# Two wide attentions: scores and attend placed next to each other on TensorE, and the pieces of the late cross-attention in another order

**Profiler page.** One profiled execution on the slowest core, in us unless ns is written; L12 is line 12 of the kernel. 1 busy time (PEld: TensorE's weight loads), 2 busy tenths in 40 slices (PEclk: granted clock), 3 DMA queues, 4 the chain that ended last, 5 costly groups with the idle time before them and its releaser, 6 DMA issues. The chain is left out here.

```text
span 2454.3 us, 90009 instructions
## 1 busy us (share of the span) xinstructions
PE 2187.9 (89%) x33039; PEld 1804.0 (74%) x33039; DVE 1887.2 (77%) x5289; ACT 1510.1 (62%) x3973; POOL 1202.0 (49%) x1151
## 2 busy tenths in 40 slices
PE   8999999987777762439999799998999999999998
PEld 7888888875555541228888588886888888888886
DVE  3888888867999986987777567775777777787785
ACT  0666666657777767538888588885444444444443
POOL 0333333327777763019999689994223232232232
PEclk8999999998999995759999899999999999999999
DMA  5000000001111100010000000000000000000000
GB/s 122 3 0 0 0 0 0 0 4 32 31 29 30 31 17 1 1 34 2 0 0 0 1 2 0 0 0 4 9 12 14 11 11 13 11 11 13 11 12 15
DMA packets 66159, 29.86 MB, mean 12 GB/s; under 512 B 19139, under 2 KB 65542, under 8 KB 66054
## 3 DMA queue, kind: packets, MB, share of 16 engines
q1 hardware_dynamic: 62642, 27.26, 4.1%
q10 hardware_dynamic: 3412, 1.19, 0.2%
HBM read 20.04 MB, written 8.39 MB: 12 GB/s over the span
## 5 line engine op out<-in xcount | busy, mean ns | idle before, releaser
L706 POOL TENSOR_TENSOR sa_sc<-sa_sc,sa_rs 128x1024 f32<-128x1024 f32 x64 | 122.0, 1905 | 317.7 <-DVE sa_rs L682 317.7
L1867 POOL TENSOR_TENSOR lo_qk_r<-lo_qk_ms,w_neg_half 128x20 f32<-128x20 f32 x64 | 227.1, 3548 | 22.3 <-DVE lo_qk_ms L1789 22.2
L1867 POOL TENSOR_TENSOR gl_qk_r<-gl_qk_ms,w_neg_half 128x20 f32<-128x20 f32 x64 | 226.3, 3536 | 14.4 <-DVE gl_qk_ms L1789 14.1
L486 POOL TENSOR_TENSOR xan_ve<-xan_mv,w_eps_ln 128x1 f32<-128x1 f32 x64 | 12.2, 191 | 399.8 <-DVE xan_mv L480 399.8
L889 ACT ACTIVATE xan_xT<-xa_misc 128x128 f32<-128x128 f32 x64 | 17.8, 278 | 297.9 <-PE xa_misc L789 267.3
L1012 POOL TENSOR_TENSOR xa_sc<-xa_sc,xa_rs 128x1024 f32<-128x1024 f32 x64 | 121.8, 1903 | 113.3 <-DVE xa_rs L972 113.3
L818 PEld LDWEIGHTS xa_qs<-xan_xT,late_x_wq 128*128 128x128 f32 x1024 | 119.9, 193 | 53.3 <-issue 53.3
L558 PE MATMUL sa_qs<-san_xT,w_a_wq 128*128 128x128 f32 x1024 | 132.2, 284 | 2.6 <-DVE sa_sc L668 2.2
L818 PE MATMUL xa_qs<-xan_xT,late_x_wq 128*128 128x128 f32 x1024 | 132.1, 282 | 0.6 <-DVE xa_sc L963 0.6
L829 PE MATMUL xa_pp<-xa_cT,late_x_wk 128*128 128x128 f32 x1024 | 131.1, 281 | 0.0
L926 ACT ACTIVATE xa_oT<-xa_oo 128x512 f32<-128x512 f32 x128 | 69.5, 594 | 97.5 <-PE xa_oo L865 97.5
(11 more groups left out here) (325 smaller groups left out, 6809.4 us busy)
## 6 DMA issues: line engine op xcount, KB each, us to landing
w_x<-in_x_dram SPq DMA_DIRECT2D x8, 512.0 KB, 7.6
ca_cx<-in_ctx_dram SPq DMA_DIRECT2D x64, 64.0 KB, 1.8
ctxT_kept<-ca_xcT SPq DMA_DIRECT2D x64, 64.0 KB, 1.6
xa_cT<-ctxT_kept SPq DMA_DIRECT2D x64, 64.0 KB, 1.8
out_dram<-xa_out SPq DMA_DIRECT2D x64, 64.0 KB, 1.6
ca_mask<-in_mask_BxSxS_ff_dram SPq DMA_DIRECT2D x64, 32.0 KB, 1.7
w_a_wq<-in_L_attn_Wq_dram SPq DMA_DIRECT2D x1, 512.0 KB
w_a_wo<-in_L_attn_Wout_dram SPq DMA_DIRECT2D x1, 512.0 KB
```

The lines of the kernel that those rows point to most:

```text
L706: pool.tensor_tensor(v, v, bcast(rs[:, s, :], 2, S), ALU.mult).then_inc(prob_done, 1)
L1867: pool.tensor_tensor(qk_r[:, s, :], qk_ms[:, s, :], k["neg_half"][:, 0:NQK], ALU.pow).then_inc(sg["qk_r"], 1)
```

**Starting point.**

| | before |
|---|---|
| time, median of 3 runs | 2451.22 us (2450.56 to 2454.05) |
| span of the profiled execution | 2454.3 us |
| TensorE matmul busy over the span | 2187.9 us (89%) |
| VectorE, ScalarE, GpSimd busy | 1887.2, 1510.1, 1202.0 us |
| one step of the self-attention, from scores to scores (302.87 to 310.33 us) | 7.46 us |
| one step of the cross-attention, from scores to scores (2107.40 to 2118.87 us) | 11.47 us |

**Computes.**

```python
def _L0_attn_ref(x, Wq, Wkv, Wout, bout, rel_emb):   # 16 heads of 64
    q = (x @ Wq).reshape(B, N, h, dh).transpose(0, 2, 1, 3) * scale
    kv = x @ Wkv
    k, v = (kv[..., :dh], kv[..., dh:])
    sim = jnp.einsum('bhid,bjd->bhij', q, k)
    ...
    sim = sim + bias.transpose(2, 0, 1)[None] * bias_scale
    sim = jnp.where(causal[None, None], -jnp.finfo(sim.dtype).max, sim)
    attn = jax.nn.softmax(sim, axis=-1)
    out = jnp.einsum('bhij,bjd->bhid', attn, v)
    out = out.transpose(0, 2, 1, 3).reshape(B, N, h * dh)
    return out @ Wout + bout
...
def _L1_xattn_ref(queries, keys, values, Wq, bq, Wk, bk, Wv, bv, Wo, bo):   # 16 heads of 64
    q = (queries @ Wq + bq).reshape(bs, nq, H, D_KEY).transpose(0, 2, 1, 3)
    k = (keys @ Wk + bk).reshape(bs, nk, H, D_KEY).transpose(0, 2, 1, 3)
    v = (values @ Wv + bv).reshape(bs, nk, H, D_VALUE).transpose(0, 2, 1, 3)
    att = jnp.einsum('bhqd,bhkd->bhqk', q, k) / np.sqrt(D_KEY).astype(np.float32)
    att = jax.nn.softmax(att, axis=-1)
    out = jnp.einsum('bhqk,bhkd->bhqd', att, v)
    out = out.transpose(0, 2, 1, 3).reshape(bs, nq, H * D_VALUE)
    return out @ Wo + bo
...
x = x + _L0_attn_ref(_layernorm(x, axis=-1), ...)
...
x = x + _L1_xattn_ref(_layernorm(x, axis=-1), ctx_1024, ctx_1024, ...)
x = x + _L1_ffn_ref(_layernorm(x, axis=-1), ...)   # tanh(((h @ w) @ w1) @ w2 + bias)
```

**Patch.** TensorE, ScalarE, VectorE and the store get another order of pieces, and the waits that guard shared banks get the counts that fit it. In the self-attention the transpose of the normed tile (`turn`) goes from between scores and attend to the end of the step, with lag 0 in place of 1. In the cross-attention attend follows scores directly, with lag 4 in place of 3 (output too); keys come before queries, values come between queries and the transposed probabilities, and the three single transposes go to the end; the lags of the last feed-forward are shorter.

```diff
--- before.py
+++ after.py
@@ -603,7 +603,7 @@
                         last = pe.matmul(yy[:, 0:D], oT[:, s, n % 2, n // 2, :], k["a_wo"][:, n, :], start=(n == 0), stop=(n == 7))
                     last.then_inc(y_psum, 1)
 
-                skewed(pe, NT, [(2, scores), (1, turn), (4, attend), (1, key_value), (1, queries), (3, turn_probs), (4, output)], 4)
+                skewed(pe, NT, [(2, scores), (4, attend), (1, key_value), (1, queries), (3, turn_probs), (4, output), (0, turn)], 4)
 
             @block.scalar
             def _(act):
@@ -650,7 +650,7 @@
                     for u in range(2):
                         act.activation(oT[:, s, u, :, :].rearrange("p m i -> p (m i)"), oo[u][:, :], ACT.Copy).then_inc(o_done, 1)
 
-                skewed(act, NT, [(1, turned), (4, outT), (1, key_value), (1, queries), (2, exponent), (3, probsT)], 4)
+                skewed(act, NT, [(4, outT), (1, key_value), (1, queries), (2, exponent), (3, probsT), (0, turned)], 4)
 
             @block.vector
             def _(dve):
@@ -761,7 +761,7 @@
                     to = to[t * P:(t + 1) * P, :] if isinstance(t, int) else to[bass.ds(t * P, P), :]
                     sp.dma_start(to, out[:, s, :]).then_inc(stored[s], 16)
 
-                skewed(sp, NT, [(0, load), (10, store)])
+                skewed(sp, NT, [(0, load), (8, store)])
                 for s in range(2):
                     sp.wait_ge(stored[s], 16 * len(range(s, NT, 2)))
 
@@ -772,27 +772,29 @@
                     after(pe, norm["xn_done"], t)
                     after(pe, norm["xT_done"], t, 1)
                     after(pe, last["xT_done"], t, 6)
-                    after(pe, tanh_done, t, 7)
+                    after(pe, tanh_done, t, 6)
                     pe.transpose(misc[:, 0:P], norm["xn"][:, s, :], ident).then_inc(norm["xT_psum"], 1)
 
                 def turn_last(t, four):
                     s = four % 2
                     after(pe, last["xn_done"], t)
                     after(pe, last["xT_done"], t, 1)
-                    after(pe, tanh_done, t, 2)
+                    after(pe, tanh_done, t, 1)
+                    pe.wait_ge(norm["xT_done"], min(t + 5, NT) if isinstance(t, int) else t + 5)
                     pe.transpose(misc[:, 2 * P:3 * P], last["xn"][:, s, :], ident).then_inc(last["xT_psum"], 1)
 
                 def product(t, four):
                     s = four % 2
                     after(pe, last["xT_done"], t)
                     after(pe, tanh_done, t, 1)
+                    pe.wait_ge(norm["xT_done"], min(t + 6, NT) if isinstance(t, int) else t + 6)
                     pe.matmul(misc[:, 3 * P:4 * P], k["l_w"][:, :], last["xT"][:, s, :], start=True, stop=True).then_inc(product_psum, 1)
 
                 def turn_back(t, four):
                     s = four % 2
                     after(pe, tanh_done, t)
                     after(pe, out_done, t, 1)
-                    pe.wait_ge(x_done, min(t + 5, NT) if isinstance(t, int) else t + 5)
+                    pe.wait_ge(x_done, min(t + 2, NT) if isinstance(t, int) else t + 2)
                     pe.transpose(yy[:, 2 * P:3 * P], th[:, s, :], ident).then_inc(back_psum, 1)
 
                 def values(t, four):
@@ -823,7 +825,7 @@
                     s = four % 2
                     landed(pe, ctx_in, t, s)
                     for b in range(2):
-                        after(pe, p_done, t, 2, per=2)
+                        after(pe, p_done, t, 3, per=2)
                         for c in range(4):
                             ch = 4 * b + c
                             final = pe.matmul(pp[b][:, c * P:(c + 1) * P], k["x_wk"][:, ch * P:(ch + 1) * P],
@@ -845,7 +847,7 @@
                 def turn_probs(t, four):
                     s = four % 2
                     after(pe, prob_done, t)
-                    pe.wait_ge(k_done, 2 * (min(t + 2, NT) if isinstance(t, int) else t + 2))
+                    pe.wait_ge(k_done, 2 * (min(t + 3, NT) if isinstance(t, int) else t + 3))
                     for e in range(2):
                         for m in range(4):
                             final = pe.transpose(pp[e][:, m * P:(m + 1) * P],
@@ -870,28 +872,27 @@
                     s = four % 2
                     after(pe, o_done, t, per=2)
                     after(pe, x_done, t, 1)
-                    after(pe, out_done, t, 6)
+                    after(pe, out_done, t, 3)
                     for n in range(8):
                         final = pe.matmul(yy[:, 0:D], oT[:, s, n % 2, n // 2, :], k["x_wo"][:, n, :], start=(n == 0), stop=(n == 7))
                     final.then_inc(y_psum, 1)
 
-                skewed(pe, NT, [(2, scores), (1, turn), (6, turn_last), (7, product), (3, turn_probs), (1, values), (1, queries), (3, attend),
-                                (1, keys), (3, output), (8, turn_back)], 4, whole_blocks=True)
+                skewed(pe, NT, [(2, scores), (4, attend), (6, product), (1, keys), (1, queries), (1, values), (3, turn_probs), (4, output),
+                                (6, turn_back), (5, turn_last), (0, turn)], 4, whole_blocks=True)
 
             @block.scalar
             def _(act):
                 def turned(t, four):
                     s = four % 2
                     after(act, norm["xT_psum"], t)
-                    after(act, last["xT_psum"], t, 5)
-                    after(act, product_psum, t, 6)
                     after(act, q_psum, t, 2, per=2)
                     act.activation(norm["xT"][:, s, :], misc[:, 0:P], ACT.Copy).then_inc(norm["xT_done"], 1)
 
                 def turned_last(t, four):
                     s = four % 2
                     after(act, last["xT_psum"], t)
-                    after(act, product_psum, t, 1)
+                    act.wait_ge(norm["xT_psum"], min(t + 6, NT) if isinstance(t, int) else t + 6)
+                    after(act, product_psum, t, 2)
                     act.activation(last["xT"][:, s, :], misc[:, 2 * P:3 * P], ACT.Copy).then_inc(last["xT_done"], 1)
 
                 def tanh(t, four):
@@ -925,7 +926,7 @@
                     for u in range(2):
                         act.activation(oT[:, s, u, :, :].rearrange("p m i -> p (m i)"), oo[u][:, :], ACT.Copy).then_inc(o_done, 1)
 
-                skewed(act, NT, [(1, turned), (6, turned_last), (7, tanh), (3, probsT), (1, values), (2, exponent), (3, outT)], 4)
+                skewed(act, NT, [(4, outT), (6, tanh), (2, exponent), (1, values), (3, probsT), (0, turned), (5, turned_last)], 4)
 
             @block.vector
             def _(dve):
@@ -974,7 +975,7 @@
                 def residual(t, four):
                     s = four % 2
                     after(dve, y_psum, t)
-                    after(dve, back_psum, t, 5)
+                    after(dve, back_psum, t, 2)
                     after(dve, xb_done, t)
                     dve.tensor_tensor(tile_of(X, t), yy[:, 0:D], xb[:, s, :], ALU.add).then_inc(x_done, 1)
 
@@ -997,8 +998,8 @@
                     landed(dve, stored, t, s, 2)
                     dve.tensor_tensor(out[:, s, :], yy[:, 2 * P:3 * P], tile_of(X, t), ALU.add).then_inc(out_done, 1)
 
-                skewed(dve, NT, [(4, residual), (9, finish), (2, softmax), (0, measure), (5, measure_last), (3, copy_x), (2, sums),
-                                 (1, queries), (0, apply), (5, apply_last), (1, keys)], 4)
+                skewed(dve, NT, [(5, residual), (7, finish), (2, softmax), (0, measure), (5, measure_last), (1, keys), (2, sums),
+                                 (1, queries), (0, apply), (5, apply_last), (4, copy_x)], 4)
 
             @block.gpsimd
             def _(pool):
```

**Predicted.** TensorE was taken to bound both changed stages; one detour of 0.2 us less in each of 2 x 64 steps gives 26 us, plus an estimated 1 us in the tail. Forecast 2425 us, range 2410 to 2445.

**Outcome.** New time over old: 0.9861, so faster.

The changed kernel takes 2418.97 us, median of 4 runs (2416.79 to 2420.34), against 2451.14 us before; the ratio is 0.9861, 95% interval 0.9847 to 0.9875. That is 32.2 us less, where 26 were forecast; 2418.97 lies inside the range.

A forecast was written before the change was run, and what follows sets the result against it.

The forecast's parts named there:

- 1 us in the tail: Tail after the last scores: TensorE's lags shrink from 8 to 6 steps, an estimated 1 us less.
- What bounds the stages: Both changed stages: TensorE bounds them, busy 666.92 of 670.00 us in the late cross-attention, VectorE 526.92.
- The cost of a detour: TensorE, 64x64 to full tiles and back: 0.09 us going in plus 0.14 us at the transpose, 0.23; 0.2 used.
- The cross-attention's share: Cross-attention: 64 steps, each one detour of 0.2 us less, 13 us of the 26 for both stages.
- The self-attention's share: Self-attention: 64 steps, each one detour of 0.2 us less, 13 us of the 26, capped by VectorE.
- The cap: Self-attention: VectorE's 7.46 us round, with 1.00 us waiting for the exponent, can shrink only to about 7.2 us.
- The strongest case for slower: VectorE's round sets the pace, exponent or softmax come 0.1 to 0.2 us later per step: about 2465 us; slower 0.09.
- every new wait: Cross-attention: keys before transposed probabilities, values before attend; each falls at least a microsecond after what releases it.

**Why the prediction was right, and where its terms were off.**

The forecast was 2425 us (2410 to 2445), from 26 us less of TensorE time at one seam in each of two stages (a seam is where one tile shape follows another), and 1 us in the tail. The time is 2418.97 us, 32.2 us less. **The main cause of the gain is the one forecast: TensorE stays in its 64x64 layout from scores to attend, and no longer goes to full 128x128 tiles and back between them in the cross-attention.** The order of the pieces decides it; no matmul went away or got shorter. With a single product put back between scores and attend and all else of the change left in, the kernel took 2438.43 us: 19.5 us of the gain gone, 0.36 us in each steady step. With the same product moved between keys and queries, it took 2418.42 us, no different. The Trainium skill's page "TensorEngine Tiling (Array Packing)", section "Tiling Modes", says that a change of the tiling mode, not of the tile, drains the array. The trace agrees in that extra time stands at each such change (0.12 us at the scores, 0.08 at the product, 0.05 at attend, 0.11 behind it); what the array does in that time it does not show, and the page gives no figure for it. For the self-attention no run put the transpose back, so its part is read from the two timelines alone.

Point by point:

- *What bounds the stages.* Right. TensorE was busy for 666.92 of 670.00 us in the late cross-attention before, and its step shrank from about 11.4 to 11.02 us by what its own seams gave up. VectorE's waits moved meanwhile: its 1.0 us per step for the exponent went, and its waits grew from 0.4 to 0.9 us for the output and from 0.5 to 0.7 us for the scores. None of that shows on TensorE.
- *The cost of a detour, 0.23 us read and 0.2 us used.* The mechanism was right, the size too small: 0.36 us in a steady step. What was off was the yardstick. The forecast took 1.89 us for 16 keys instructions as undisturbed; but these stood directly behind attend and themselves carried 0.11 us of the way back. Undisturbed they take 1.78 us in the changed kernel. It also left out the far end of the detour: when attend follows, the scores take 0.11 us less (1.09 to 0.98 us), and attend itself 0.05 less. Putting one product back between the two cost 0.12 at the scores, 0.08 on the product, 0.05 at attend and 0.11 on the group behind. The queries, which the forecast used for the way in, do not tell it cleanly: they gained 0.10 us (1.98 to 1.88), but the 128x64 values ran just before them in one kernel and just after them in the other.
- *The cross-attention's share, 13 us forecast.* It gave 25.3 us between first and last scores (0.40 per step; 1.6 us of it belong to a lower granted clock in one early step of the profiled kernel before; in steady steps 11.42 us on average became 11.02, of which the seam is 0.36). Its tail gave 3.7 us instead of the estimated 1.
- *The self-attention's share, 13 us forecast.* It gave 6.4 us (475.7 to 469.3). TensorE's seams shrank there too: in an ordinary step scores, transpose, attend and output product together got 0.29 us cheaper, but 0.15 us came back as a wait in front of the queries. They overwrite the two PSUM banks of the scores, and wait until VectorE has biased both. In both kernels the bias starts 1.23 us after the scores do, its pair takes 1.29 us and the release 0.05 us, so that the queries can start after 2.57 us. Before, TensorE was busy with other pieces for 2.87 us until then (1.09 + 0.26 + 1.02 + 0.33 + 0.17); with cheaper seams and the transpose moved away it is for only 2.47 (0.98 + 0.99 + 0.33 + 0.17). Every fourth step (7.72 us) did not shrink at all: there VectorE is 0.33 us late, and the wait for the bias was already there before.
- *The cap.* The forecast did name VectorE as the cap in the self-attention, but through its full round and the exponent, at 7.2 us per step. Shortening VectorE's row maximum by 1.0 us left the time at 2418.77 us, so that was the wrong wait. Letting each half of the queries wait for its own bank took the changed kernel to 2405.87 us, and the kernel before only from 2452.79 to 2448.38 us. The forecast said that every new wait falls at least a microsecond after its release, but for the cross-attention alone; for the self-attention it did not reckon with the old wait for the bias, whose cover the change took away.
- *The strongest case for slower, 2465 us by a delayed exponent.* It did not occur.
- *The sum.* The cross-attention gave 12 us more than forecast, the tail 3 more and the self-attention 7 less, so that the sum is only 6 us off (8 by the profiled spans). That these errors partly cancelled is luck, and the 26 us were closer than the terms behind them.

Most of what makes every fourth self-attention step longer is the same wait for the bias. With each half of the queries waiting for its own bank, the long step fell from 7.72 to 7.46 or 7.49 us in the kernel before, and to 7.35 to 7.38 in the changed one; with the softmax first in VectorE's step it was gone in the kernel before (2446.68 us against 2452.68), while the changed kernel took 2428.38 us with that order, since its transpose then waits for the late norm. Why VectorE begins that step 0.33 us late stays open: the traces name nothing. The kernel writes four steps per pass of its loop, so the turn of the loop is a suspect, not tested. In the changed kernel the long step stays 0.2 us above the shortest one of 7.17, most of it between the start of the scores and that of attend; the cause of that is open.

**What to carry to other kernels.**

On a saturated TensorE the order of groups has a price of its own: put pieces of one tile shape next to each other, and count the changes of shape per step. To read that price, compare the same group with full tiles on both sides and with a small one beside it, by start-to-start distances: the profile books the price as busy time of the same matmuls and shows no idle time. A neighbour of the seam is no yardstick. When a piece moves away from between a producer and a consumer that wait on each other through a third engine, add up again what is left to cover that engine's time, and make each wait no wider than the bank that it protects.

**What the runs showed of the hardware.**

- One detour from 64x64 tiles to one full-size product and back costs TensorE 0.36 us: 0.12 at the scores before it, 0.08 on the product, 0.05 at attend and 0.11 on the group behind. The 0.11 falls on whatever follows, and was seen to move from the product to the keys.
- At the return to full tiles the first weight load has no head start: load and first matmul of the product behind attend start together (2066.44 us), while between full-size groups the load starts 0.11 us ahead (keys behind the product, 2066.66 and 2066.77). The same 0.11 us is what the group behind the small tiles takes longer.
- The 128x64 value tiles cost about 0.10 us on the full-size group ahead of them as well (queries 1.88 us ahead of values, 1.78 for the same number of instructions elsewhere).
- A wait of 0.10 us in front of the queries was listed as no idle time of TensorE (the longer one of every fourth step was, with 0.27 us at the weight load): it lengthened the distance behind the value projection (0.17 to 0.27 us) and added 0.05 us to the queries (1.84 to 1.89 us), whose weight load and matmul then begin together at 302.32 us instead of 0.06 us apart.
